# Quantizing one weight block ahead of, not behind, the second MLP half in a fused transformer layer

## The diff under test

In B2's loop the job of tile t is emitted between `stageB2m(t)` and `stageB2c(t - 1)` instead of behind both. No instruction is added or taken away.

```diff
     for t in range(T_own):
         stageB2m(t)
+        if wj_i < len(wjobs):
+            emit_wjob(wj_i)
+            wj_i += 1
         if t > 0:
             stageB2c(t - 1)
         if t + 1 < T_own:
             stageB2oai(t + 1)
-        if wj_i < len(wjobs):
-            emit_wjob(wj_i)
-            wj_i += 1
     stageB2c(T_own - 1)
```

## The program it belongs to

```python
xn = _layernorm(x)
def attn_ref(x):                       # x is xn
    q, k, v = qkv(_rmsnorm(x, scale1)) # 16 heads of 64
    q, k = exp(-0.5*q*q), exp(-0.5*k*k)
    kv = einsum('bhnd,bhne->bhde', k, v)
    out = einsum('bhnd,bhde,bhn->bhne', q, kv, z)
    x = x + gamma * (out @ proj_w.T + proj_b)
    hdd = gelu(_rmsnorm(x, scale2) @ conv1_w.T + conv1_b)   # 1024 -> 2048
    return x + gamma * (hdd @ conv2_w.T + conv2_b)          # 2048 -> 1024
def ffn_ref(x):
    h = silu(fp4_linear(x, w_gate)) * fp4_linear(x, w_up)   # 1024 -> 2816
    return fp4_linear(h, w_down)       # fp4_linear rounds x and w by blocks of 16
return x + attn_ref(xn) + ffn_ref(xn)
```

## Baseline

| what | value |
|---|---|
| time, median of 2 runs | 3789.64 us (3786.59 to 3792.7) |
| profiled execution: time, span | 3766.1 us, 3764.5 us |
| busy over the span: PE, DVE, ACT, POOL | 42%, 60%, 20%, 16% |
| B2's loop: granted clock, 1900 to 2283 us | 0.77 |
| busy in these 383 us: PE, DVE, ACT, POOL | 240.6, 227.9, 83.7, 76.9 us |
| first Abs of the jobs of t = 1, 2, 3, 4 | at 1883.42, 1908.86, 1931.97, 1957.17 us |
| first Abs of the job of t = 14 | at 2283.81 us |
| Abs of the 384-column piece of t = 15, first Abs of the next job | at 2330.15, 2350.12 us |

### Its profile

How to read it: one execution, slowest core, us unless ns; L and a number is a source line. 1 busy time by engine, 2 the same in 40 slices (tenths; PEclk the granted TensorE clock), 3 DMA queues, 4 the chain that set the end, 5 groups by cost and what they waited for, 6 DMA issues and landing times.

```text
span 3764.5 us, 28254 instructions; the slowest of 8 cores (3749.2 to 3764.5 us)
## 1 busy us (share of the span) xinstructions
PE 1571.6 (42%) x7343; PEld 706.5 (19%) x7488; DVE 2263.1 (60%) x3865; ACT 763.3 (20%) x1155; POOL 608.5 (16%) x453
## 2 busy tenths in 40 slices
PE   0554554568861222300366664005424334241079
PEld 0222222224430111100122221002212112110024
DVE  1798888884343778861255556513676776767201
ACT  0433333344430111100121222002212122121000
POOL 0222222220000111110022221102212222121000
PEclk9977777789985656655687777557667667675579
DMA  4212122122104111113421121062000000000662
GB/s 166 73 65 73 61 71 72 60 73 68 62 24 114 57 58 53 65 57 111 108 73 68 69 69 57 23 131 52 16 8 16 16 8 16 16 8 16 120 150 101
DMA packets 219655, 237.31 MB, mean 63 GB/s; under 512 B 173028, under 2 KB 173028, under 8 KB 218470
## 3 DMA queue, kind: packets, MB, share of 16 engines
q1 hardware_dynamic: 194502, 151.07, 14.9%
q0 software_dynamic: 13472, 51.92, 4.3%
q10 hardware_dynamic: 11520, 32.51, 2.2%
HBM read 127.46 MB, written 66.58 MB: 52 GB/s over the span
## 4 chain that ended last, share of the span: by engine, by line
DVE 50%; PE 17%; DMA 11%; issue 11%; SPq 4%; POOL 3%; ACT 2%; DVEq 1%; ACTq 0%; POOLq 0%
DVE q_m L376 3%; DVE q_lt L373 3%; DVE q_amax L330 3%; DMA wldB<-conv_wT 3%; DVE q_a L360 2%; DVE q_g L409 2%; DVE q_m L388 2%; DVE q_m L394 2%; DVE q_m L406 2%; DVE q_m L400 2%; DMA wqld<-w_down 2%; DVE q_m L382 2%; PE PA L1012 2%; DVE q_lt L385 2%; DVE q_m L391 2%
## 5 line engine op out<-in xcount | busy, mean ns | idle before, releaser
L355 POOL TENSOR_TENSOR q_ss<-q_sgn,q_hs 128x1024 f32<-128x1024 f32 (+1 forms) x140 | 248.0, 1771 | 1838.6 <-DVE q_hs L346 897.5
L1012 PE MATMUL PA<-wgT,xqTall 128*128 128x512 bf16 x375 | 113.8, 451 | 743.7 <-ACT hsila L1026 486.1
L373 DVE TENSOR_SCALAR q_lt<-q_a 128x1024 bf16<-128x1024 f32 (+1 forms) x140 | 137.1, 979 | 142.7 <-POOL q_a L360 142.7
L360 DVE TENSOR_TENSOR q_a<-q_a,q_inv 128x1024 f32<-128x1024 f32 (+1 forms) x48 | 92.3, 1923 | 202.3 <-ACT q_a L326 195.9
L1012 PEld LDWEIGHTS PA<-wgT,xqTall 128*128 128x128 bf16 x384 | 41.0, 110 | 804.4 <-issue 776.4
L360 POOL TENSOR_TENSOR q_a<-q_a,q_inv 128x1024 f32<-128x1024 f32 x92 | 181.8, 1976 | 0.0
L575 PE MATMUL PA<-wTs,xTa 128*128 128x512 bf16 x225 | 102.6, 456 | 187.2 <-ACT xTa L570 174.5
L326 ACT ACTIVATE q_a<-wqld 128x1024 f32<-128x1024 f32 x76 | 71.7, 944 | 474.0 <-DMA wqld<-w_down 227.3
L575 PE MATMUL PB<-wTs,xTb 128*128 128x512 bf16 x256 | 119.8, 468 | 76.5 <-ACT xTb L570 61.8
L575 PE MATMUL PA<-wTs,xTb 128*128 128x512 bf16 x225 | 105.7, 470 | 99.5 <-ACT xTb L570 93.1
L376 DVE TENSOR_SCALAR q_m<-q_a 128x1024 bf16<-128x1024 f32 (+1 forms) x140 | 142.0, 1014 | 0.0
(11 more groups left out here) (242 smaller groups left out, 4519.3 us busy)
## 6 DMA issues: line engine op xcount, KB each, us to landing
xb<-x_all SPq DMA_DIRECT2D x64, 512.0 KB, 4.3
wldB<-conv_wT SPq DMA_DIRECT2D x32, 512.0 KB, 3.6
wld<-qkv_wT SPq DMA_DIRECT2D x8, 1536.0 KB, 6.7
wqld<-w_gate POOLq DMA_DIRECT2D x22, 512.0 KB, 4.5
wqld<-w_up POOLq DMA_DIRECT2D x22, 512.0 KB, 4.6
wqld<-w_down POOLq DMA_DIRECT2D x16, 704.0 KB, 5.3
hqspill<-hq ACTq DMA_DIRECT2D x16, 704.0 KB, 3.1
wgq<-wqout POOLq DMA_DIRECT2D x22, 256.0 KB, 2.4
```

The lines of the kernel that those rows point to most:

```text
L355: oprw(p, 'gpsimd', lambda g, NB=NB, W=W, sgn=sgn, hs=hs, ssb=ssb: g.tensor_tensor(ssb.ap[:, 0:W].rearrange("p (a b) -> p a b", b=QB), sgn ...
L360: oprw(p, u_eng, lambda g, NB=NB, W=W, inv=inv, qa=qa: g.tensor_tensor(qa.ap[:, 0:W].rearrange("p (a b) -> p a b", b=QB), qa.ap[:, 0:W].re ...
L373: oprw(p, 'vector', lambda g, W=W, q_a=q_a: g.tensor_scalar(q_lt.ap[:, 0:W], q_a.ap[:, 0:W], 0.25, None, ALU.is_gt), reads=[q_a], writes=[ ...
L1012: oprw(p, 'tensor', lambda T, kc=kc, occ=occ, w=w, pg=pg, t=t: T.matmul(pg.ap[:, 0:w], xqTallC[kc].ap[:, kc * S_core + t * 128:kc * S_core ...
```

## Measured

Change in run time: +1.2%.

The kernel became slower by 1.2%: the median went from 3792.89 us (15 runs) to 3823.13 us (16 runs), and the ratio is 1.0123, with a 95% interval of 1.0085 to 1.0161. Of 3792.89 us that is 46.7 us (32 to 61). The two plain medians differ by less, 30 us, since the times spread, before from 3761.33 to 3825.62 us and after from 3817.55 to 3908.77 us, and the two sets of runs fill that spread differently. The lowest times differ by 56 us.

The account below looks back on a forecast made before the run. The prediction took the weight job and the tile's matmuls to become one loop of 37.3 us against 32.7: 51 us over 11 rounds, plus 1 for narrow jobs and 7 at the end, sum 59; 3848 us, range 3822 to 3864.

Parts of the forecast that it names:

- The direction and the mechanism: In B2, the weight job's loop and the tile's matmuls beside it become one loop; slower, 37.3 us per round against 32.7.
- TensorE's part: conv2 and conv1 within the new round of B2's loop: 17.8 us, or about 19.2 with a slower first half of conv2.
- The sum: All extra time forecast for B2's loop: 51 us over 11 rounds, 1 for narrow jobs, 7 at the end, 59 us.
- conv2's first half: On TensorE in B2's round, taken as likely to need 6.57 us instead of 5.10 behind a longer pause.
- The step per round: Growth of each wide round of B2's loop: 37.3 us against 32.7, 4.6 us more, 51 us over 11 rounds.
- The narrow jobs: Jobs of t = 1 to 3: rounds of 25.4, 23.1 and 25.2 us, the new loop needing about 24.5; cost 1 us.
- The end of the loop: conv2 of t = 14 and 15 both precede the next job: some 27 us against 20.0, 7 more.
- The way to no slowdown: conv2 starts 3 us earlier, TensorE at full clock takes 16.4 us, a late load leaves slack: time about 3795 us.

## Review

### Why the prediction was right, and which term was too large

**The direction and the mechanism held.** It was forecast that moving the weight job ahead of the second MLP half ties two loops together which had run side by side. The trace after shows just that. Before, the first Abs of a job waited for its load, and rounds took 33.0 us (core 0). After, the load had landed (VectorE began to read the block 2.1 to 5.6 us before ScalarE reached it), and the Abs stood on ScalarE behind the last Gelu, that one behind conv1, conv1 behind conv2 on TensorE, conv2 behind the copies, and these behind the previous job's Abs of 384 columns. That round took 36.8 us.

**The main cause of the slowdown** is this order on ScalarE, and above all its link from the Gelus to the next job's Abs. With only the first Abs and Sign of each job, and the preparation that goes with them, emitted ahead of the tile's four Gelus, and all else as in the change, the round fell from 36.8 to 33.6 us, and the loop from the second job to the last from 622.6 to 584.3 us, against 572.4 before. So 38 of 50 us came back. The kernel's ratio to that of before fell from 1.012 to 0.9997 (0.9941 to 1.0052), further than this link alone explains: the same edit also let the stage's first job run ahead of its first Gelu, which shortened VectorE's wait there from 34.14 to 3.62 us. The Trainium skill, page "PSUM — Partial Sum Buffer", section "Engine vs sequencer instructions", says that ScalarE's, VectorE's and GpSimd's queues are strictly first in, first out; the trace agrees, with an Abs that ran right behind a Gelu, 5.6 us after another engine had begun to read the same data.

**TensorE's part stands in the round in full.** In the changed kernel conv2 and conv1 took 18.5 us of it (mean of nine rounds on core 0). With the pause ahead of them filled with matmuls that nothing reads they ran at the full clock, took 16.3 us, and the rounds so filled fell from 36.8 to 34.3 us. It goes the other way too: on core 4 of the profiled execution after, whose granted clock was lower (0.67 against 0.71 on core 0 in this stage), they took 20.7 us and the round 38.9. In the kernel before they took 18.3 us and weren't in the round at all. Nor were they where ScalarE's order alone was put back and the store held back: on core 5 of that run they grew from at most 19.2 to between 21.0 and 21.9 us for the last rounds, and these stayed at 32.5 to 33.0 us.

**The sum was somewhat too large:** 59 us were forecast, against 46.7 us by the ratio (32 to 61) and 50.3 us in the stage's stretches on core 0. Most of the excess is conv2's first half. It was taken at 6.57 us, "as behind TensorE's longer pause, which I take as likely since the pause grows". The pause did grow, from 10.8 to 13.4 us between the starts of the two transposes before (core 0, all but the first of the wide rounds) to 15.7 after, but the first half took 5.74 us on average after and 5.64 us before (ten and nine rounds of core 0). The 6.57 us did stand behind a pause of 17.7 us and the 5.10 behind one of 11.8. But in the ten rounds of that core with pauses of 10.9 to 12.6 us the half takes from 4.8 to 6.4 us, and behind the one pause of 17.5 us on core 0 it took 5.2: two single rounds could not show what a longer pause costs. So conv2 and conv1 took 18.5 us, not 19.2, and the round 36.8, not 37.3. The forecast also set its round against that of core 6 (32.7 us), and core 0 had 33.0. The step per round was thus 3.8 us, not 4.6, which is 9 us in 11 rounds, all of the difference to 50.3.

**The time itself was hit with little to spare.** 3848 us were forecast, and the median was 3823.13, 1 us inside the lower end of the range (3822 to 3864). The plain medians lie only 30 us apart, where core 0's spans lie 55.3 us apart: that the time fell inside the range owes something to its width, while the step in the loop is what the sum had right.

**The smaller terms came out, one of them by luck.** The narrow jobs cost 1.1 us against 1 forecast. But their rounds took 25.0 to 25.6 us where 24.5 had been forecast, and in the kernel before they took 24.2 to 25.9 on core 0, not the 23.1 to 25.4 of core 6: two deviations that cancel. The end of the loop cost 6.9 us against 7. From the Abs of 384 columns of t = 15 to VectorE's start on the next job it took 27.5 us against some 27 forecast, because conv2 of the last two tiles stands in between. The wait was not at the next Abs, which ran after 19.0 us, but on VectorE, which began the job 8.5 us after its data had come, behind the last additions.

**The way to no slowdown did not come about.** It asked for the full clock in TensorE's part, 16.4 us of it, and for a late load that would swallow the rest. With the full clock brought about by filler the part took 16.3 us, and the filled rounds were still 1.3 us longer than before on core 0 (34.3 against 33.0), the loop 22.5 us longer (594.9 against 572.4); the ratio, 1.0045 (0.9985 to 1.0105), is too coarse to tell this from none. The load did land later there, 0.6 to 0.9 us ahead of the Abs in eight of the nine filled rounds (2.1 to 5.6 us in the change alone), and in the ninth the Abs waited for it; in the other eight TensorE's part still came last and set the round.

**One thing in the first comparison was not foreseen.** With ScalarE's old order back and only VectorE's additions left behind the job, the round was 34.4 us, not 33.0. It was not VectorE's order as such: the store of y1 then went out 0.26 us behind the job's load, and that load took 6.8 us instead of 5.5. With the store held back until the load had landed the loads took 5.0 to 5.5 us and the round 32.8. The Trainium skill, page "DMA: Bandwidth & Descriptors", section "Queues, rings and completion order", says that each DMA engine takes turns between the queues it has work for, packet by packet; the 6.8 us beside 5.5 agree with that, but no run here shows the turns themselves.

### What to carry to other kernels

When two loops run side by side on shared engines, write out for each in-order engine what stands between one loop's last step and its next first step, before moving a block of code. Here the same instructions in another order put Gelus that wait for TensorE between a job and its next one, and a part that had been hidden became 18.5 us of a 36.8 us round. If such a block has to be moved, emit the step that only waits for a load ahead of the steps that wait for another engine: here that took the wide rounds from 36.8 to 33.6 us, with 33.0 before the change. Then look where else the edit acts before its ratio is read as the worth of one link: this one also freed the stage's first job, and a loss left at the loop's end didn't show in the time. And see what moves with it: two additions that came some 4 us earlier, counted from the issue of a load, cost 1.3 us per round through the store behind it.

### What the runs showed that was not expected

- TensorE's clock fell behind a short gap. After 12 us of full work at a granted clock of 1.00, a gap of 3 us and 2.3 us of sparse transposes and waits left it at 0.52 when conv2 began, and conv2's first half took as long (5.0 to 6.5 us) as behind a pause of 15 us without any work. With the gap filled but for 0.5 us before the transposes and 0.4 us before conv2 it stayed at 1.00 and the half took 3.61 us.
- A longer pause did not cost more: 15.7 us against 10.8 to 13.4 us between the starts of the two transposes went with 5.74 us against 5.64 us for conv2's first half, which varied by nearly 2 us between the rounds of either kernel.
- A job whose Abs stood behind the stage's first Gelu kept VectorE waiting for 34.14 us; with the Abs ahead of that Gelu the wait was 3.62 us.
- A 704 KB load took 6.8 us with a store of 512 KB issued 0.26 us behind it, and 5.5 us with the store 4 us behind.
